# Output projection as three float32r products of high parts and rests, in place of float32 products

### What does this kernel compute?

```python
# x: (2, 512, 512), 32 heads of 16, hidden 2048, all float32
h = layernorm(x)
q, k, v = h @ Wq.T + bq, h @ Wk.T + bk, h @ Wv.T + bv
att = softmax(where(causal, q @ k.T / sqrt(16), -inf))
y = (att @ v) @ Wo.T + bo            # the output projection
x = x + layernorm(y)
h = layernorm(x)
gate, up = ternary(h, gate_w, gate_scale), ternary(h, up_w, up_scale)
z = ternary(silu(gate) * up, down_w, down_scale)
x = x + layernorm(z)
```

### Which lines change?

The weights `wo_sb` are split at the end of the second block: ScalarE writes the high part `woH` and GpSimd subtracts it to get the rest `woL`, in four pieces each. In the third block ScalarE's copy of a turned tile becomes its high part `attnH`, VectorE subtracts that from PSUM to get `attnL`, and TensorE forms three float32r products in place of one float32 product. TensorE's waits on the copy become waits on `attnL`. VectorE forms the rests of tiles 0 to 3 ahead of stage 0 of the norms, and those of two further tiles ahead of stages 1 and 2. To make room, the ring of raw FFN weights has 4 places in place of 6, and the FFN's four small buffers lie in `wo_sb` and `woH`.

```diff
@@ second block
+                for k in range(KT):
+                    pool.wait_ge(c_woH, k + 1)
+                    pool.tensor_tensor(woL[:, k, :], wo_sb[:, k, :], woH[:, k, :].bitcast(F32), ALU.subtract).then_inc(c_woL, 1)
...
+                act.wait_ge(c_wo, 16)
+                for k in range(KT):
+                    act.activation(woH[:, k, :], wo_sb[:, k, :], ACT.Copy).then_inc(c_woH, 1)
@@ third block
-            attnT = v_sb[:, LT + 2:LT + 4, :].rearrange("p a (k t) -> p a k t", k=KT)
+            attnH = sb("attnH", [P, 2, KT, P], F32R, ph)
+            attnL = sb("attnL", [P, 2, KT, P], F32R, ph)
...
-            RD = 6
+            RD = 4
...
-            silu = sb("silu", [P, 2, L], F32, ph)
-            hid = sb("hid", [P, 2, L], F32, ph)
-            hidH = sb("hidH", [P, 2, L], F32R, ph)
-            hidL = sb("hidL", [P, 2, L], F32R, ph)
+            silu = wo_sb[:, 0:2, :]
+            hid = wo_sb[:, 2:4, :]
+            hidH = woH[:, 0:2, :]
+            hidL = woH[:, 2:4, :]
@@ turn_attn
-                    wait(pe, c_aTc, t - 1)
+                    wait(pe, c_aL, t - 1)
@@ project
-                    pe.wait_ge(c_aTc, t + 1)
+                    pe.wait_ge(c_aL, t + 1)
...
-                        mm = pe.matmul(y_ps[t % LT][:, :], attnT[:, t % 2, k, :], wo_sb[:, k, :], start=k == 0, stop=k == KT - 1)
+                        for part, w in ((attnH, woH), (attnL, woH), (attnH, woL)):
+                            first, last = k == 0 and part is attnH and w is woH, k == KT - 1 and w is woL
+                            mm = pe.matmul(y_ps[t % LT][:, :], part[:, t % 2, k, :], w[:, k, :], start=first, stop=last)
@@ TensorE's program
-                pe.wait_ge(c_wo, 16)
+                pe.wait_ge(c_woL, KT)
@@ VectorE's program
+                def attn_low(t):
+                    dve.wait_ge(c_aTc, t + 1)
+                    wait(dve, c_y, t - 1)
+                    dve.tensor_tensor(attnL[:, t % 2, :, :], g_ps[t % 2][:, :].rearrange("p (k t) -> p k t", k=KT),
+                                      attnH[:, t % 2, :, :].bitcast(F32), ALU.subtract).then_inc(c_aL, 1)
+                attn_low(0)
+                attn_low(1)
                 for p in range(STAGES - 1):
+                    for t in range(2 * p + 2, min(2 * p + 4, TT)):
+                        attn_low(t)
                     norms(p)
```

More of the change, by code:

```diff
@@ L603, in sandwich_block @@
         wo_sb = sb("wo_sb", [P, KT, D], F32)
+        woH = sb("woH", [P, KT, D], F32R)
+        woL = sb("woL", [P, KT, D], F32R)
         bo_sb = sb("bo_sb", [P, D], F32)
@@ L607, in sandwich_block @@
         c_wo = sem("wo_loaded")
+        c_woH = sem("wo_high_ready")
+        c_woL = sem("wo_low_ready")
         c_small = sem("small3_loaded")
@@ L932, in sandwich_block @@
             c_aTc = sem("attnT_copied")
+            c_aL = sem("attn_low_ready")
             c_y = sem("y_ready")
@@ L1002, in turn_x2 @@
                     if 2 <= t < LT:
-                        pe.wait_ge(c_aTc, TT)
+                        pe.wait_ge(c_aL, TT)
                     if t >= LT:
@@ L1086, in copy_attnT @@
                     wait(act, c_y, t - 1)
-                    act.activation(attnT[:, t % 2, :, :], g_ps[t % 2][:, :].rearrange("p (k t) -> p k t", k=KT),
+                    act.activation(attnH[:, t % 2, :, :], g_ps[t % 2][:, :].rearrange("p (k t) -> p k t", k=KT),
                                    ACT.Copy).then_inc(c_aTc, 1)
```

### Where does the old version spend its time?

One profiled execution on the slowest core, in us unless ns is written; L12 is line 12 of the kernel. 1 busy time (PEld: TensorE's weight loads), 2 busy tenths in 40 slices (PEclk: granted clock), 3 DMA queues, 4 the chain that ended last, 5 costly groups with the idle time before them and its releaser, 6 DMA issues. The chain is left out here.

```text
span 502.7 us, 7508 instructions
## 1 busy us (share of the span) xinstructions
PE 419.5 (83%) x2874; PEld 236.1 (47%) x2874; DVE 294.8 (59%) x524; ACT 224.5 (45%) x285; POOL 168.3 (33%) x176
## 2 busy tenths in 40 slices
PE   0889969505799899999968996989999999999990
PEld 0778858402334343434324442545555645555550
DVE  4683277525877888787611598776554375322236
ACT  3417947010467777777861256522222514222222
POOL 4422084920133333333332439399840100000000
PEclk9999989955579999999988997999999999999996
DMA  8995146162121212121075301223300002000002
GB/s 275 412 417 184 33 154 241 49 195 84 34 64 34 66 34 67 34 65 35 2 255 188 125 0 43 83 81 89 104 1 0 0 1 85 1 1 0 1 1 83
DMA packets 32596, 45.47 MB, mean 90 GB/s; under 512 B 4144, under 2 KB 24624, under 8 KB 30640
## 3 DMA queue, kind: packets, MB, share of 16 engines
q1 hardware_dynamic: 32560, 44.99, 26.5%
HBM read 36.46 MB, written 8.39 MB: 89 GB/s over the span
## 5 line engine op out<-in xcount | busy, mean ns | idle before, releaser
L855 DVE TENSOR_REDUCE mx<-pair 128x2 f32<-128x1024 f32 (+2 forms) x96 | 97.2, 1043 | 30.1 <-PE pair L754 29.8
L826 ACT ACTIVATE probs<-pair,scale_e 128x1024 f32<-128x1024 f32 x80 | 88.9, 1114 | 39.6 <-PE pair L768 39.3
L714 POOL TENSOR_SCALAR_AFFINE_SELECT probs<-probs 128x512 f32<-128x512 f32 x64 | 40.0, 637 | 99.2 <-ACT probs L826 99.2
L1058 PE MATMUL gate_ps<-x2T,gate_t 128*128 128x512 f16 x256 | 62.5, 388 | 1.9 <-ACT x2T L1093 1.9
L746 PE MATMUL pair<-w_sb 48*128 48x512 f16 (+3 forms) x256 | 37.8, 333 | 27.7 <-PEq L134 22.3
L1058 PE MATMUL up_ps<-x2T,up_t 128*128 128x512 f16 x256 | 60.9, 381 | 0.0
L1269 DVE SCALAR_TENSOR_TENSOR hid<-up_ps,us_n,silu 128x512 f32<-128x512 f32 x32 | 24.0, 750 | 62.2 <-PE up_ps L1058 62.2
L1035 PE MATMUL down_ps<-w_sb,hidH 128*128 128x512 f32 x128 | 56.3, 440 | 2.9 <-DVE hidL L1272 2.9
L1035 PE MATMUL down_ps<-w_sb,hidL 128*128 128x512 f32 x128 | 51.0, 398 | 0.0
L399 PE MATMUL proj<-xT,w_sb 128*128 128x512 f32 x192 | 47.1, 403 | 3.8 <-POOL w_sb L308 3.8
L790 PE MATMUL o_ps<-probs,vals 128*32 128x256 f32 (+2 forms) x640 | 49.1, 401 | 1.1 <-POOL probs L714 1.1
(11 more groups left out here) (118 smaller groups left out, 594.3 us busy)
## 6 DMA issues: line engine op xcount, KB each, us to landing
raw<-in_gateT SPq DMA_DIRECT2D x4, 1024.0 KB, 13.9
raw<-in_upT SPq DMA_DIRECT2D x4, 1024.0 KB, 22.1
raw<-in_downT SPq DMA_DIRECT2D x4, 1024.0 KB, 8.8
u_raw<-in_upT SPq DMA_DIRECT2D x16, 256.0 KB, 3.7
d_raw<-in_downT SPq DMA_DIRECT2D x16, 256.0 KB, 2.8
q_parts<-parts SPq DMA_DIRECT2D x24, 128.0 KB
k_parts<-parts SPq DMA_DIRECT2D x24, 128.0 KB
w_sb<-q_parts SPq DMA_DIRECT2D x32, 96.0 KB, 2.6
```

The lines of the kernel that those rows point to most:

```text
L714: pool.affine_select(out=tri, in_=tri, compare_op=ALU.is_ge, fill=0.0, base=0, pattern=[[0, GH], [1, P]], channel_multiplier=-1).then_inc( ...
L826: act.activation(probs[:, g % 2, u, :, :], bank_of("exp", g, u)[:, :, :], ACT.Exp, scale=scale_e[:, 0:1]).then_inc(a_exp, 1)
L855: dve.tensor_reduce(maxima[:, :, pairs[0]:pairs[-1] + 1, r], bank_of("max", n, u)[:, :, 0:len(pairs) * w].rearrange("p a (j t) -> p a j t" ...
L1058: mm = pe.matmul(banks[a][:, :], w[:, kt, bass.ds(ht * P, P)], x2T[:, part, kt, b * L:(b + 1) * L], start=kt == 0 and part == 0, stop=kt = ...
```

### How long did it take before?

| | |
|---|---|
| median of three runs | 501.33 us |
| profiled execution, its own time | 504.43 us |
| its span in the trace | 502.7 us |
| granted clock, mean | 0.931 of full speed |
| PE / DVE / ACT / POOL busy | 83% / 59% / 45% / 33% |
| second block's last instruction ends (DVE L872) | 267.96 us |
| third block: first turn of a tile | 268.70 us |
| first and last projection (L995) begin | 270.02 and 299.28 us |
| stage 2 of the norms ends (DVE L1213) | 303.34 us |
| FFN's first matmul (L1058) | 309.66 us |

### What did the forecast say?

The prediction took TensorE's projections, then from tile 3 VectorE's norms, as the bound; TensorE's 5 us gain is lost in waits, after the split's 4 us and 5.6 us of rests, and the FFN begins about 10 us later: 511 us, between 506.5 and 515.

### What happened to the run time?

Change in run time: +1.9%.

The changed kernel takes 512.38 us, the median of six runs (510.39 to 515.13), beside 502.32 us for the kernel before in the six runs made with it. The ratio is 1.0189, with a 95% interval of 1.0155 to 1.0222. The ratios here are those on record, over each kernel's undisturbed executions and the executions of the kernel before made with them, and can differ by some 0.2% from the ratio of the two medians. The profiled execution has a span of 510.2 us, 502.7 before. That is 7.5 us more, while the medians are 10.1 us apart: the profiled execution of the kernel before was one of its longer ones (504.43 us), and the two attention blocks ended at different times, as follows.

What follows compares the result with a forecast made beforehand.

Steps and rivals of the forecast that it cites:

- The split of the weights: End of the attention block: GpSimd's four subtractions of about 1.16 us each end the block near 272 instead of 268 us, 4 us.
- The gain of TensorE: Projection in the third block: twelve float32r products take 2.82 us against 3.44 us, 0.6 us less a tile, 5 us in all.
- The order of the work: Third block: ScalarE normalises stage 0 before copying tile 4, VectorE's rest follows; TensorE waits about 3.5 us, as much at tile 6.
- That step: Projection of tile 6, behind stage 1 of the norms: TensorE waits as long as at tile 4, about 3.5 us.
- The sum: Third block: stage 0 ends near 290.4 us, stage 1 at 302, stage 2 near 313; FFN begins about 10 us later.
- with the split hidden too: Strongest way to the other side: VectorE's rests fit its waits, TensorE stays the bound, the split also hides; 498 us.
- the first rest: Third block, in the way to the other side: 0.8 us added, standing with the split's 4 us against 5 us saved.
- The FFN: After the third block: the FFN itself stays as it is, with steps of 5.35 us.
- its ring of four places: FFN: the shorter ring of raw weights, refilled four steps ahead, should not hold the steps of 5.35 us.

### Why was the prediction right?

**The main cause.** The projection's TensorE work did become shorter, but the work that makes the float32r operands was put on the path. In the changed kernel the stretch from the end of the attention to the FFN is 52.60 us, 41.70 us before. With the subtractions that give the tiles' rests left out and the three products kept, it is 42.61 us, and the whole kernel takes 502.82 us, the same as before the change (ratio 0.9989, 0.9956 to 1.0021). So these eight subtractions on VectorE, with the waits that their place brings, are the larger part: 9.99 us in the two traces, 9.6 us by the medians of all executions. The split of the weights costs the other part: moved to the start of the attention, the stretch is 4.11 us shorter. With both gone the stretch is 38.88 us and the kernel takes 499.15 us, ratio 0.9908. From there the steps are: 2.8 us gained by the products against the kernel before, 9.6 us lost when the tiles' rests are put back (48.49 - 38.88), 4.1 us lost when the split is put back (52.60 - 48.49). That is the 10.9 us. TensorE's clock has a share in the first two steps. The first projected tile took longer than at the full clock by 1.6 us before the change, 0.8 us with both gone, 2.2 us with the split moved alone and 2.0 us in the changed kernel; so some 0.8 us of the gain and 1.4 us of the 9.6 us are the clock's. Whether the rests have a part in that was not tried.

**The gain of TensorE**, forecast at 0.6 us a tile. It holds: the twelve products of a tile, at the full clock, take 2.84 us from their first start to the turn behind them (278.76 to 281.60 us), against 3.44 us for four float32 products. One float32 product costs 0.86 us and one float32r product 0.235 us, a factor of 3.7. The Trainium skill, FP8 and Floating Point Precision, TensorE Precision Notes, has true float32 as four passes through the array. The 3.7 in this trace is near that if a float32r product is one pass, which no run here shows.

**The split of the weights**, forecast to hold up the next block by 4 us because GpSimd ends near 272 us. It ended at 270.23 us, in a trace whose attention ended 1.8 us earlier; VectorE's wait at the start of the block grew from 0.33 to 4.42 us. Right, and confirmed by moving the split to the start of the attention, where the wait was 0.33 us again and the attention ended at 265.34 us.

**The order of the work**: VectorE forms the rest of tile 4 only after stage 0 of the norms and after ScalarE's normalising. TensorE was forecast to wait 3.5 us there, and waited 3.02 us. The same was forecast for tile 6, behind stage 1, and there it waited only 0.84 us. The copy of tile 6 stands ahead of ScalarE's second normalising and was made at 296.61 us; VectorE formed its rest at 299.85 us, right behind stage 1; and TensorE, whose tile 4 had come late and in part at half clock, was at work until 299.76 us. So the queue of ScalarE does not hold tile 6, but tile 7, whose rest only VectorE waited for. That step was too large. It cost the forecast little, because from stage 0 on the path ran through VectorE: with two of three products taken away the stages stayed 11.1 and 12.5 us apart. What counts is VectorE's own waiting, 2.07 us after stage 0 and 1.46 us after stage 1, and with ScalarE's copies put ahead of its normalising the FFN came 3.04 us earlier. The rest of the 10 us is chiefly VectorE's own work, 8 x 0.70 = 5.6 us by its length. Two runs bear that out: with the split moved and ScalarE's order changed the stretch is 43.17 us, and with the split moved and the rests left out 38.88 us. These 4.3 us, 5.1 us with the first tile's clock made equal, are what the rests cost when ScalarE's order does not hold them. A part of it is again order: stage 0's first addition begins at 283.56 us, behind the rests of tiles 2 and 3, though tile 1's last product began at 281.37 us. No run moved these two rests behind stage 0.

**The sum**: the norm stages were forecast to end at 290.4, 302 and 313 us and the FFN to begin 10 us later. They ended at 288.8, 299.9 and 312.5 us, and the FFN began 9.1 us later. Counted from the attention's end in each trace, as the times should be compared, the stages were forecast at 22.4, 34.0 and 45.0 us and stood at 22.6, 33.8 and 46.3 us, and the FFN began 10.9 us later. The forecast of 511 us met 512.38 us. That it is so near is in part luck: the stretch was 0.9 us longer than forecast and the FFN 1.6 us shorter, and these offset. Stage 2 came 1.3 us later than forecast, and 0.8 us of that is two additions of VectorE that took 2.10 us in place of 1.28 us. One figure of the forecast was added up wrongly: with the split hidden too, 0.8 us for the first rest against 5 us saved gives about 497 us from 501.33 us, and not 498 us.

**Not in the forecast**: TensorE's clock. After 5.6 us without work at the seam, the first projected tile took 4.80 us from its first product to the next turn, 2.84 us at the full clock. The window from its start was granted 0.58 of full speed:

```profile
273.60:278.60 5.00, 5.00 (x14) 3.95 (x15) 0.69 (x1) 0.00 (x0) 3.24 (x3) 0.58 0.90 273
```

The same tile took 5.01 us before the change, also with a part at half clock, so in this tile, which is on the path, the shorter work brought only 0.2 us. The Trainium skill, TensorE: Matmul & The Clock Gate, What's actually happening, says that the throttled state is the default and that activity releases it. The traces agree: the two levels are seen as 0.50 and 1.00 of full speed, and the half clock stands behind stretches with an idle TensorE, though not behind every one.

**The FFN** was forecast to stay as it is, and its ring of four places to suffice. It sufficed: the steps did not grow. But they became shorter, 5.31 us in place of 5.36, and from the FFN's first matmul to the end it was 1.6 us less. The eight down products take 2.03 us from their first start to the next product, 2.07 us before. From the FFN's first matmul on, the traces of all kernels with this layout and three products took 191.1 to 191.7 us, so the step is steady. The change moved their operands to other buffers; whether that is the reason was not tried.

### What carries over to other kernels?

A cheaper form of a product has to be priced with the work that makes its operands, on the engine that makes them and at its place in that engine's order. Here 0.6 us a tile were saved on TensorE and 0.7 us a tile put on VectorE, which then set the pace; and 3 us of waiting came only from copies queued behind an operation that did not need to go first. In this kernel all engines enter a block together, so work for the next block that is set at the end of the one before held up every engine, by 4.1 us; at the start of the attention its cost was not seen: the attention ended at 265.34 to 267.81 us in the three kernels with it there, and at 265.30 to 267.96 us in the others.

### What did the runs show of the hardware that was not expected?

With less work TensorE ran slower later: with one product of three in the projection, the FFN's first 10 us were granted 0.70 of the full clock and the next 20 us 0.91, against 0.83 and 1.00, and from there to the end it took 3.4 us longer, more than the 2.9 us gained up to the FFN. The mean clock of all executions agrees: 0.900 to 0.908 in the four of this kernel, 0.913 to 0.919 in the six of the changed kernel. The profiled execution was the longest of the four, though, and by the medians one product of three was still 2.5 us faster. That the idle time in the projection is the reason was not tried by itself.

Two kernels with the same instructions in the projection of the first tile ran it in 2.86 us and in 5.08 us. In both TensorE had been idle for about 1.5 us at the seam, and in one the clock had stayed at full (1.00 and 0.50 of full speed in the tile's windows above). So 2 us of a single trace can be the clock's state, and kernels that differ by less than that in this stretch have to be compared in several runs.

VectorE was slower beside GpSimd's work: the two additions to `xr` took 2.10 us in one stage and 1.28 us in the stage before. This is the timeline of the kernel after:

```profile
294.46 1.28 DVE L1220 TENSOR_TENSOR xr<-xr,v_sb 128x512 f32<-128x512 f32 x2
...
304.79 1.17 POOL L1357 TENSOR_TENSOR xh<-v_sb,xh 128x512 f16<-128x512 f32 x1 [0.21 <-ACT xh L1130]
305.00 2.10 DVE L1220 TENSOR_TENSOR xr<-xr,v_sb 128x512 f32<-128x512 f32 x2
```

The Trainium skill, GPSIMD Engine Reference, Specifications, calls the memory interfaces of GpSimd shared with VectorE, with contention when a VectorE instruction has two inputs in SBUF; these additions have two, and the rows agree with that: the statistics that follow them, with one input, took 1.27 us beside GpSimd's work, no longer than elsewhere. No run isolated it.
